# A five-stage graph network kernel: one chunk register loaded in each slot, and the store of stage E two slots further forward

### What does this kernel compute?

```python
# 1: two SAGE layers
neigh = segment_sum(h[src], dst) * (1 / max(degree, 1))[:, None]
h = relu(h @ W_self + neigh @ W_neigh + b)
# 2: plain sum
out = segment_sum(h[src], dst)
# 3: one weight matrix per edge type, and a self loop
out = relu(sum_r segment_sum(where(type == r, h[src] @ weight[r], 0), dst) + h @ self_loop_w.T)
# 4: weighted sum
out = segment_sum(h[src] * edge_weight[:, None], dst)
```

### Which lines change?

Seven or four registers loaded together at the head of a round become four registers of which one is loaded in each slot, right behind the slot's spread. In C and E (`by_act`) the load is for the slot four on, of which `relate` and `spreading` then both read the same register; in the other stages it is for the next slot. The store of stage E is issued for slot n + 2 in place of n, as C's is already; `land`, which waits for the last stores, counts accordingly.

```diff
-        def steps(eng, stages, begin_round=None):
-
-            def round_of(n, i, more):
-                for u in range(U):
-                    m = None if n is None else n + u
-                    if begin_round and u == 0:
-                        begin_round(i * U if n is None else n)
-                    step(m, u, i, stages, more)
+        def steps(eng, stages):
...
             with eng.Fori(begin, last) as i:
-                round_of(None, i, False)
+                for u in range(U):
+                    step(None, u, i, stages, False)
...
-                steps(act, [(placing, 7), *of_edges, (store(act), 0)])
-            if norm:
+                steps(act, [(placing, 7), *of_edges, (store(act), 2)])
+            if chained:
                 land(act, stored, 1, 2)
-                land(act, h_stored, 1, 0)
+                if norm:
+                    land(act, h_stored, 1, 0)
...
-            chunk_registers = [dve.alloc_register(q(f"chunk{k}")) for k in range(2 * U - 1 if chained else U)]
-            chunks = []
-
-            def load_chunks(n):
-
-                skip = max(0, -5 - n) if isinstance(n, int) else 0
-                wanted = chunk_registers[skip:]
-                chunks[:] = [None] * len(chunk_registers)
-                if wanted:
-                    dve.load(wanted, ids[0:1, 2, bass.ds(n + 5 + skip, len(wanted))])
-                    chunks[skip:] = [dve.snap(reg, min_val=0, max_val=T) for reg in wanted]
+            chunk_registers = [dve.alloc_register(q(f"chunk{k}")) for k in range(U)]
+
+            def load_chunk(n, u):
+
+                dve.load(chunk_registers[u], ids[0:1, 2, bass.ds(n, 1)])
+
+            def chunk_of(u):
+
+                return dve.snap(chunk_registers[u], min_val=0, max_val=T)
 
             def relate(n, u, r):
-                c0 = chunks[U - 1 + u]
+                if isinstance(n, int) and n < U:
+                    load_chunk(n, u)
+                c0 = chunk_of(u)
...
             def spreading(n, u, r):
-                c0 = chunks[(u - 1) % U]
+                if isinstance(n, int) and n == 0 and not by_act:
+                    load_chunk(n, u)
+                c0 = chunk_of(u)
...
                 v.tensor_tensor(spread[:, u % 2, :, :, :], rows, picks, ALU.mult).then_inc(spread_made[u], 1)
+                if by_act:
+                    load_chunk(n + U, u)
+                else:
+                    load_chunk(n + 1, (u + 1) % U)
```

More of the change, by code:

```diff
@@ L502, in phase @@
         hot = sb(q("hot"), [128, NCH, C])
-        if chained:
+        by_act = chained
+        if by_act:
             rel, apart = sb(q("rel"), [128, U, K]), sb(q("apart"), [128, 2, K, 128])
@@ L594, in step @@
                     stage(r + (u + ahead) // U)
-        def steps(eng, stages, begin_round=None):
-            def round_of(n, i, more):
-                for u in range(U):
-                    m = None if n is None else n + u
-                    if begin_round and u == 0:
-                        begin_round(i * U if n is None else n)
-                    step(m, u, i, stages, more)
+        def steps(eng, stages):
             last = eng.value_load(iters[0:1, 0:1], min_val=NG, max_val=-(-SMAX // U))
-            for n in range(-max(s[1] for s in stages) // U * U, U, U):
-                round_of(n, n // U, True)
+            for n in range(-max(s[1] for s in stages), U):
+                step(n, n % U, n // U, stages, True)
             counted = [s[1] for s in stages if len(s) > 2]
@@ L612, in steps @@
                 with eng.Fori(1, begin) as i:
-                    round_of(None, i, True)
-                for n in range(begin * U, NG * U, U):
-                    round_of(n, n // U, True)
+                    for u in range(U):
+                        step(None, u, i, stages, True)
+                for n in range(begin * U, NG * U):
+                    step(n, n % U, n // U, stages, True)
                 begin = NG
             with eng.Fori(begin, last) as i:
-                round_of(None, i, False)
+                for u in range(U):
+                    step(None, u, i, stages, False)
         def land(eng, sems, per_use, ahead):
@@ L1042, in _ @@
             if degrees:
-                steps(dve, [(add_up, 3), (clamp, 3), (add_own, 2), (invert, 3), (average, 3), (spreading, 5)], load_chunks)
+                steps(dve, [(add_up, 3), (clamp, 3), (add_own, 2), (invert, 3), (average, 3), (spreading, 5)])
             elif relational:
-                steps(dve, [(kinds, 14, "pair"), (add_up, 3), (choose, 10, "pair"), (mix, 1), (spreading, 5)], load_chunks)
+                steps(dve, [(kinds, 14, "pair"), (add_up, 3), (choose, 10, "pair"), (mix, 1), (spreading, 5)])
             elif norm:
-                steps(dve, [(relate, 8), *early, (centre, 2), (variance, 1), (add_up, 3), *late, (total, 3), (reciprocal, 0), (last, 0), (spreading, 5)], load_chunks)
+                steps(dve, [(relate, 8), *early, (centre, 2), (variance, 1), (add_up, 3), *late, (total, 3), (reciprocal, 0), (last, 0), (spreading, 5)])
             elif sage:
-                steps(dve, [(add_up, 3), (mix, 1), (average, 3), (add_own, 2), (spreading, 5)], load_chunks)
+                steps(dve, [(add_up, 3), (mix, 1), (average, 3), (add_own, 2), (spreading, 5)])
             else:
-                steps(dve, [(relate, 8), *early, (add_up, 3), *late, (spreading, 5)], load_chunks)
+                steps(dve, [(relate, 8), *early, (add_up, 3), *late, (spreading, 5)])
 def load_weights(nc, io, keepers):
```

### Where does the old version spend its time?

How to read it: one execution, slowest core, us unless ns; L and a number is a source line. 1 busy time by engine, 2 the same in 40 slices (tenths; PEclk the granted TensorE clock), 3 DMA queues, 4 the chain that set the end, 5 groups by cost and what they waited for, 6 DMA issues and landing times. The chain is left out here.

```text
span 4950.7 us, 92674 instructions
## 1 busy us (share of the span) xinstructions
PE 3541.4 (72%) x16161; PEld 2546.7 (51%) x16161; DVE 3849.9 (78%) x9615; ACT 1459.0 (29%) x3623; POOL 3224.6 (65%) x2754
## 2 busy tenths in 40 slices
PE   5888888705999994666646666666999997466667
PEld 3444444404666663444424444445888886355555
DVE  6788888725898987999968888886888887466666
ACT  1222222101222220000015555553333331355545
POOL 2777777777777607777548888105888881677740
PEclk9677777757999998888878888888999999788889
DMA  1222222203444434555534444333444443233332
GB/s 39 91 91 91 90 88 89 70 2 100 141 141 141 138 118 123 154 154 154 149 85 122 120 121 120 103 107 83 122 123 122 122 122 110 73 101 103 102 90 93
DMA packets 536130, 533.21 MB, mean 108 GB/s; under 512 B 107762, under 2 KB 485618, under 8 KB 536052
## 3 DMA queue, kind: packets, MB, share of 16 engines
q1 hardware_dynamic: 255284, 252.16, 16.9%
q10 hardware_dynamic: 192960, 214.26, 12.6%
q0 software_dynamic: 87808, 66.01, 7.5%
HBM read 288.61 MB, written 243.43 MB: 107 GB/s over the span
## 5 line engine op out<-in xcount | busy, mean ns | idle before, releaser
L678 POOL DMA_INDIRECT far<-X,edges x784 | 908.8, 1159 | 437.4 <-issue 232.3
L678 POOL DMA_INDIRECT far<-Y,edges x784 | 913.7, 1165 | 402.5 <-issue 227.7
L678 POOL DMA_INDIRECT far<-H,edges x392 | 600.8, 1533 | 383.3 <-POOLq L47 264.2
L704 PE MATMUL B_ps_sum<-B_spread,B_place 128*128 128x256 f32 x1278 | 393.4, 454 | 267.4 <-DVE B_spread L869 129.8
L150 POOL DMA_INDIRECT placed_dst<-load,row x392 | 402.2, 1026 | 188.7 <-issue 119.2
L150 POOL DMA_INDIRECT placed_src<-load,row x392 | 397.5, 1014 | 119.6 <-issue 119.6
L704 PEld LDWEIGHTS B_ps_sum<-B_spread,B_place 128*128 128x128 f32 x1278 | 263.9, 221 | 396.9 <-DVE B_place L860 195.1
L704 PE MATMUL A_ps_sum<-A_spread,A_place 128*128 128x260 f32 x1278 | 333.3, 397 | 184.4 <-DVE A_spread L869 132.7
L349 DVE SCALAR_TENSOR_TENSOR junk<-iota,blk,acc 128x208 f32<-128x208 f32 x784 | 332.7, 425 | 162.2 <-PE acc L211 140.4
L702 PE MATMUL C_ps_sum<-C_xb,ident 128*128 128x256 f32 x418 | 174.2, 505 | 349.0 <-DVE C_spread L869 216.9
L704 PE MATMUL C_ps_sum<-C_spread,C_place 128*128 128x256 f32 x1254 | 376.2, 445 | 0.0
(11 more groups left out here) (250 smaller groups left out, 8265.0 us busy)
## 6 DMA issues: line engine op xcount, KB each, us to landing
D_hb<-H SPq DMA_DIRECT2D x216, 128.0 KB
E_xb<-X SPq DMA_DIRECT2D x216, 128.0 KB
A_hb<-S SPq DMA_DIRECT2D x213, 128.0 KB
B_hb<-S SPq DMA_DIRECT2D x213, 128.0 KB
D_xb<-X SPq DMA_DIRECT2D x213, 128.0 KB
B_xb<-in_x SPq DMA_DIRECT2D x212, 128.0 KB
C_xb<-X SPq DMA_DIRECT2D x212, 128.0 KB
Y<-A_made ACTq DMA_DIRECT2D x208, 128.0 KB
```

Of the source, the lines that this page charges most:

```text
L678: nc.gpsimd.indirect_dma_start(out=far[:, c, 0:D], out_offset=None, in_=io[rows_of][0:NB * BLK, :], in_offset=bass.IndirectOffsetOnAxis(ap ...
L704: mm = nc.tensor.matmul(p[:, 0:sums], place[:, u % held, k, :], spread[:, u % 2, k, :, :].rearrange("p c d -> p (c d)"), start=(k == 0 and ...
```

### What were the times without the change?

| what | us |
|---|---|
| median of three runs | 4958.52 (4950.54 to 4963.01) |
| the profiled execution, its own time | 4952.54 |
| its span | 4950.7 |
| busy: VectorE (DVE) | 3849.9 (78%) |
| busy: TensorE (PE) | 3541.4 (72%) |
| busy: GpSimd (POOL) | 3224.6 (65%) |
| busy: ScalarE (ACT) | 1459.0 (29%) |
| first to last running sum of A | 1163.3 to 1855.3 |
| of B | 1890.8 to 2516.3 |
| of C | 2568.9 to 3368.9 |
| of D | 3425.3 to 4203.7 |
| of E | 4267.5 to 4945.8 |

### Faster or slower?

Faster: a run takes 3.8% less time than it did.

The changed kernel takes 4766.27 us (median of four runs, 4764.45 to 4773.3) against 4958.01 us for the kernel before: a ratio of 0.9617, 95% interval 0.96 to 0.9634. That is 192 us less, and it lies inside the range of the prediction. The profiled execution spans 4762.6 us against 4950.7.

What follows compares the result with a forecast made beforehand. VectorE, idle during register loads, was taken to pace A, C and E, TensorE D, and gathers nearly B. Gains of 40, 5, 55, 0 and 60 made 160 us: 4958.5 - 160 = 4798, rounded to 4800 us, range 4760 to 4865.

Steps and rivals of the forecast that it cites:

- A single load is hidden behind a spread: All stages: most of a single load hides behind a 0.95 us spread; 0.05 us a slot still shows.
- The rival: A, B, C: four single loads a round each leave 0.4 us bare, time about 4985 us; chance of slower 0.04.
- A, 40 us counted: Stage A: TensorE is busy 648 of 700 us, so of 48 us about 40 come through.
- B, 5 us counted: Stage B: slots arrive just as the gathers end, so only the last rounds' gaps, about 5 us, are gained.
- C, 55 us counted: Stage C: 64.6 us idle in front of the distances, less 10 still showing, gives 55 us gained.
- D, nothing counted: Stage D: paced by TensorE, so nothing is gained.
- E, 60 us counted: Stage E: waits of 83 and 71 us go, but gathers hold the last group back; 60 us gained.
- the tail behind the last gather: Stage E: 36 slots follow, at some 2.8 us instead of 3.2; sums end near 4877 us, not 4946.
- some 9 us for more waiting for TensorE: Stage E: waiting for TensorE, 74.2 us already, grows, so the gain is counted as 60 us.
- The store's move: Stage E: moving the store two slots forward ends the 71.1 us wait for stores to leave the running sum.

### Why the prediction came out right in total and wrong in three of its stages

**The main cause of the gain: the bare loads of registers.** VectorE stood idle at the head of each round while its queue loaded four or seven registers, 48.4 us in A, 23.8 in B, 64.6 in C and 82.9 in E. With one load behind each spread these were 0, 0, 0.5 and 4.3 us. What made the loads bare was their length. In the kernel before, the group stood behind a spread too, the last of the round, and began while it ran: in one round of E the load of seven registers took 1.63 us against the spread's 0.96, and with the 0.5 us that its queue took after the load VectorE lay idle for 1.58 us. A load of one register, 0.31 us in the median, and such a pause fit under the spread. The single loads without the move of the store gave 4756.5 us, a ratio of 0.9588 to the kernel before, against 0.9617 for the whole change; the intervals of the two overlap. The single loads are thus enough for the whole of the measured gain; the store's move adds nothing measurable beside them. TensorE's granted clock rose with the whole change, from 0.859 to 0.894 of its full level in the mean of the execution, and the prediction had no term for it. It played no part in A, where it was 1.00 before and after and 44.8 us were gained; its share in B, C and E was not separated.

**"A single load is hidden behind a spread": right.** The load took 0.31 us as a median and the spread 0.95. I had feared 0.05 us a slot of what still shows, 10 us in each of C and E; it was 0.5 and 4.3. The rival, that the queue's 0.4 us after a load would lie bare in each slot, failed for this placement, but it describes what happens at another: with the load in front of the placement of the same slot, A took 762.4 us, more than the 692.0 of the kernel before, and the whole 4895.29 us.

**A, 40 us counted, 44.8 measured: right.** The gap of 48.4 us went and nearly all of it came through. TensorE is now busy 639.6 of 647.2 us and VectorE 625.2, while VectorE waits for TensorE only once, 1.7 us; which of the two limits A now was not tried.

**B, 5 us counted, 26.1 measured: wrong step.** I held that B was kept back by its gathers, since its slots arrived just as the gathers ended, and took it as given that the gathers would end no sooner. They did: the first to last issue took 556.9 us in place of 578.9. The gathers of B, before and after:

```profile
L678 POOL DMA_INDIRECT far<-Y,edges x392: 940/1092/2350, 1863.8 to 2442.7; - x196
L676 POOL DMA_INDIRECT far<-Y,edges x392: 940/1093/2496, 1817.8 to 2374.7; - x196
```

The 23.8 us of bare loads went, and 4.8 us of waiting for TensorE, while VectorE's waits for gathers rose only from 19.5 to 28.1 us. No row of waits of the kernel before named the gathers behind the start of B, so they did not pace it, though they were close: from the first to the last sum of the changed kernel VectorE waits 9.1 us for them. My estimate is that with gathers 22 us slower, as before, most of the gain would have turned into such waits and come near the 5 us counted. Why they went faster, 1125 ns each in place of 1188 in the mean over most of B, stays open.

**C, 55 us counted, 16.4 measured: wrong step.** The idle time in front of the distances (the instruction with which VectorE starts a slot of C) went even more fully than foreseen, from 64.6 to 0.5 us. What I left out was the next engine in line: ScalarE's queue. In the changed kernel VectorE waits 31.3 us for a square root that it had not waited for, and 13.4 us for two other results of ScalarE in place of 4.7. ScalarE's arithmetic is only 412.9 of 783.6 us, so that its busy share (53%) says nothing of it; its queue also loads the numbers of the blocks and issues two stores a slot, 405 from the first to the last sum. That this is the cause was shown by moving the second store to SyncE's queue: every wait for ScalarE went, and C took 730.2 us, 69.8 less than before the change, and the whole kernel 4712.29.

**D, nothing counted, 0.7 us measured: right.** It waits for TensorE, which is busy 711 of 778 us; its loads were covered already.

**E, 60 us counted, 102.6 measured: right mechanism, wrong terms.** I said that both waits, 83 us for loads and 71 for the store, would go and that the gathers would then hold E until the last was issued. So it was: the last gather is issued 551.7 us after the first in the kernel before and 553.9 in the changed one, VectorE waits for them in 33 places in place of 4, and with every second gather left out E took 500.2 us in place of 575.7. The term that was mis-sized is the tail behind the last gather. I took it as 36 slots in both kernels, at 3.2 and 2.8 us. In fact 58 sums were left in the kernel before, which was far behind its gathers, in 172 us (3.0 each); in the changed one 33 were left, in 69 us (2.1 each). The prediction's own numbers could have told: 36 slots at 3.2 us are 115 us, and it had the sums of the kernel before end 172 us behind the last gather. Then I took off some 9 us for more waiting for TensorE, and that step was wrong in direction: these waits fell from 74.2 to 59.3 us, with the granted clock at 0.95 in place of 0.87.

**The store's move.** I had added its 71 us to the 83 of the loads before cutting both to what the gathers leave. Alone it is worth 56 us in E (622.3 against 678.3, the whole 4902.54 us); beside the single loads it is worth nothing measurable: with the single loads and the store left where it was, E took 571.8 us with 75.7 us of waiting for the store, and 36 sums were left behind the last gather against 33. The move turns waits for a store into waits for gathers and for TensorE.

**The total.** The misses were 5 + 21 - 39 + 1 + 43, 31 us in sum, and the forecast of 4800 was 34 us above the measured time. Had only C been missed, the forecast would have been 39 us too low: the total was saved by luck, by errors of opposite sign.

### What carries over to other kernels?

Register loads cost an engine's queue time by the register. They are hidden as long as the load and the pause behind it (0.4 to 0.5 us here) are shorter than the instruction that runs meanwhile: behind a spread of 0.95 us one register was hidden and four or seven were not, and one register right in front of its use, behind shorter instructions, lay bare. When a gap on the pacing engine goes, ask for each stage which engine, queue or stream of gathers is next, and add up a queue's own work (loads, issues of DMA) beside its engine's busy share: in C that queue kept back 53 us. Two waits of one stage, both of which give way to the same limit, are not added, and how far a stage lags behind its gathers is read by counting the slots left when the last gather goes out.

### What did the runs show of the hardware?

- A load of registers grows by about 0.22 us a register: in the kernel before four took 0.97 us in B and seven 1.63 us in C, and one takes 0.31 us in both in the changed kernel (medians). The median of four in A was 1.27 us and that of one 0.41: the same load is slower there, and nothing here says why. The Trainium skill, "Runtime: NRT & Kernel Launch", section "Instruction fetch mechanics", gives some 200 ns a register for such loads, also in bulk; the slope here, for loads from SBUF, agrees. Its page "DMA: Bandwidth & Descriptors", section "Latency and other measured facts", puts the floor of a `tensor_load` at about 600 ns. Here a load of one register took 298 ns at least and 310 in the median, so the measurement decides.
- Between the end of such a load and the next instruction of its engine some time passes: in one round each of the kernel before, 0.4 us in A, 0.45 in B and 0.5 in E.
- The same gathers do not take the same time each: 1188 ns in the mean in the middle of B before and 1125 after; in E 1120 ns in the changed kernel and 1073 with the store put back. What makes them longer was not tried.
